# Two graph-attention layers: recurrence interleaved with statistics, roots by Newton steps, residual in per-column operations

### What does this kernel compute?

```python
x = _layernorm(x + L0(x, W, bias, att, ...))   # 4 heads, hyperbolic
x = _layernorm(x + L1(x, W, att_src, att_dst, bias))   # 1 head

# both layers, for the edges of one destination and a self loop:
ex  = exp(scores - smax[seg])
den = segment_sum(ex, seg)
out = segment_sum(ex / clip(den[seg], MIN_NORM) * x_j, seg)

# layer 0 then maps the rows back; the norm is a square root
n = clip(norm(u), MIN_NORM);  p = tanh(n) * u / n;  clip of |p| at MAX_NORM

# layernorm
(x - m) / sqrt(v + 1e-5)
```

### What does the change do?

- Powers leave GpSimd. VectorE computes both reciprocal roots with a guess from the bits and three Newton steps, whose small instructions alternate with those of the softmax of another chunk.
- The recurrence of chunk t-1 alternates, column by column, with the statistics (`bn_stats`, `bn_aggr`) of the older chunk.
- Layer 0: the scaling by the norm's factor leaves ScalarE; VectorE multiplies and adds the residual in one instruction for each column. The sum of squares is taken by ScalarE's accumulator, in 14 activations in place of one, and not by a reduction on VectorE.
- Layer 1: ScalarE scales the gathered rows (`ease`, 15 activations) in place of VectorE; the scaling of the self-loop rows leaves ScalarE, the product with the weights and two wide additions leave VectorE, and 28 per-column instructions come in their place. `ob` has two buffers for four. GpSimd's gathers wait for `joined` as well.
- ScalarE normalises at the end of a step.

The diff, cut to its core:

```diff
@@ gpsimd
+                                if not first:
+                                    pool.wait_ge(joined, lth(i, u - 4))
                             gated(pool, listed[u % 4], lfill(i, u, 4) * 48, gate)
                             ...
-                            gathers(u, range(0, 9))
-                        for u in step(part, t, LS):
-                            pool.wait_ge(varasked, lth(i, u))
-                            pool.tensor_tensor(rs[u % 2][:, :], ve[u % 2][:, :], g.mhalf[:, 0:K], ALU.pow
-                                               ).then_inc(scale, 1)
-                        ... (layer 0: one gather, the power of the norm) ...
-                            gathers(u, range(10 if first else 9, K))
+                            gathers(u, range(0, K))
@@ scalar
-                    nc.scalar.activation(sq[:, :, :], ob[u % 4][:, :, :], ACT.Square).then_inc(squared, 1)
-                def scale_rows(u): ...   # 14 activations
+                    for k in range(K):
+                        last = nc.scalar.activation(sq[:, k, :], ob[u % 4][:, k, :], ACT.Square,
+                                                    accum_out=ssq[u % 2][:, k:k + 1])
+                    last.then_inc(squared, 1)
+                def ease(u):
+                    act.wait_ge(raised, lth(i, u))
+                    for k in range(K1):
+                        last = nc.scalar.activation(r[u % 4][:, k, 0:D], r[u % 4][:, k, 0:D], ACT.Copy,
+                                                    scale=e[:, 0, k:k + 1])
+                    last.then_inc(eased, 1)
                     ...
+                        for u in step(part, t, 1):
+                            raise_scores(u)
+                            if not first:
+                                ease(u)
                         ... (lift in layer 0, copies, raise_merged, store_rows, tanh) ...
-                            for u in step(part, t, 1):
-                                scale_rows(u)
+                        for u in step(part, t, LS):
+                            normalise(u)
@@ vector
-                            v.wait_ge(scaled, lth(i, u))
+                            if first:
+                                for k in range(K):
+                                    own.mark(stt(o[:, k, :], o[:, k, :], nf[:, k:k + 1], xu[:, k, :], ALU.mult, ALU.add))
+                            else:
+                                own.link(tt(xu, xu, bias1, ALU.add))
-                                own.link(tt(x[u % 2][:, :, :], x[u % 2][:, :, :], se[u % 4][:, :, 0:D], ALU.add))
+                                for k in range(K):
+                                    own.mark(stt(xu[:, k, :], se[u % NS][:, k, 0:D], w[:, 1, k, 0:1], xu[:, k, :],
+                                                 ALU.mult, ALU.add))
+                                own.wait()
                                 v.sem_inc(lifted, 1)
-                            own.link(tt(o[:, :, :], o[:, :, :], x[u % 2][:, :, :], ALU.add))
-                            (bn_stats x14, bn_aggr x14, + EPS)
+                                for k in range(K):
+                                    own.mark(stt(o[:, k, :], r[u % 4][:, k + 1, 0:D], w[:, 0, k, 0:1], xu[:, k, :],
+                                                 ALU.mult, ALU.add))
                             own.wait()
+                            v.sem_inc(joined, 1)
                         ...
-                            for k in range(1, K1):
-                                own.link(stt(rr[:, k, 0:D], rr[:, k - 1, 0:D], f[:, 0, k:k + 1], rr[:, k, 0:D],
-                                             ALU.mult, ALU.add))
+                        for k in range(K):
+                            for u in body:
+                                own.wait(added)
+                                rr = r[u % 4]
+                                added = own.mark(stt(rr[:, k + 1, 0:D], rr[:, k, 0:D], fac[u % 4][:, 0, k + 1:k + 2],
+                                                     rr[:, k + 1, 0:D], ALU.mult, ALU.add))
+                            for u in tail:
+                                if not body:
+                                    own.wait()
+                                own.mark(nc.vector.bn_stats(st[:, k, :], ob[u % NO][:, k, :]))
+                                if k > 1:
+                                    own.mark(nc.vector.bn_aggr(mv[u % 2][:, k - 2, :], st[:, k - 2, :]))
+                        ...
+                        if rooting:
+                            asked_ = half_bits()      # bits = va >> 1
+                        ... m = max(...) of body ...
+                            asked_ = guess()          # root = ROOT_GUESS - bits
+                        ... e2 = ... of body, merged ...
+                            for _ in range(2):
+                                asked_ = square()     # rq = root * root
+                                asked_ = correct()    # rc = -0.5 * rq * va
+                                asked_ = refine()     # root = (rc + 1.5) * root
+                        ... den = ... of body, alternating with the third square, correct, refine ...
```

More of the change, by code:

```diff
@@ L1453, in phase_layer @@
         x = sb("x", [P, K, D])
-        ob = sb("ob", [P, K, D], nb=4)
+        ob = sb("ob", [P, K, D], nb=4 if first else 2)
+        NO = len(ob)
         origin = sb("origin", [P, K], I32) if first else None
@@ L1466, in phase_layer @@
         sq = one("sq", [P, K, D]) if first else None
-        nr = sb("nr", [P, 4, K])
+        NR = 2 if first else 1
+        va = one("va", [P, NR, K])
+        bits = one("bits", [P, NR, K], I32)
+        rq = one("rq", [P, NR, K])
+        rc = one("rc", [P, NR, K])
+        rt = sb("rt", [P, NR, K])
+        nm, nt, nf = [one(n, [P, K]) for n in ("nm", "nt", "nf")]
+        ssq = sb("ssq", [P, K])
         st = one("st", [P, K, 6])
         mv = sb("mv", [P, K, 2])
-        ve = sb("ve", [P, K])
-        rs = sb("rs", [P, K])
         sh = sb("sh", [P, K])
@@ L1527, in _ @@
                             if part == RUN:
-                                sp.wait_ge(mixed, lth(i, u - 4))
+                                sp.wait_ge(merged, lth(i, u - 4))
                             with nc.allow_non_contiguous_dma(reason="one word of each partition"):
@@ L1569, in _ @@
                 for i, part in lunits(pool):
-                    for t in lsteps(part, LS):
+                    for t in lsteps(part, 0):
                         for u in step(part, t, 0):
@@ L1645, in lift @@
                     act.wait_ge(lifted, lth(i, u))
-                    if not (part == FILL and u == 0):
-                        act.wait_ge(normasked, lth(i, u - 1))
-                    nc.scalar.activation(sq[:, :, :], ob[u % 4][:, :, :], ACT.Square).then_inc(squared, 1)
[L1650 to L1656, removed]
-                    for k in range(K):
-                        last = nc.scalar.activation(rows[:, k, 0:D], rows[:, k, 0:D], ACT.Copy, scale=by[:, k:k + 1])
-                    last.then_inc(scaled, 1)
+                    if not (part == FILL and u < 2):
+                        act.wait_ge(rooted, lth(i, u - 2))
+                    for k in range(K):
+                        last = nc.scalar.activation(sq[:, k, :], ob[u % 4][:, k, :], ACT.Square,
[7 more added lines that the diff above has]
+                    last.then_inc(eased, 1)
                 def normalise(u):
@@ L1666, in normalise @@
                     for k in range(K):
-                        last = nc.scalar.activation(xn[u % 2][:, k, :], ob[u % 4][:, k, :], ACT.Identity,
-                                                    bias=sh[u % 2][:, k:k + 1], scale=rs[u % 2][:, k:k + 1])
+                        last = nc.scalar.activation(xn[u % 2][:, k, :], ob[u % NO][:, k, :], ACT.Identity,
+                                                    bias=sh[u % 2][:, k:k + 1],
+                                                    scale=rt[(u + LS) % 2][:, 0, k:k + 1])
                     last.then_inc(normed, 1)
@@ L1704, in _ @@
                                 moved_half(u, 0)
[L1705 to L1709, removed]
                             for u in step(part, t, 1):
@@ L1715, in _ @@
                             for u in step(part, t, 2):
-                                scale_rows(u)
-                        else:
-                            for u in step(part, t, 1):
-                                raise_scores(u)
+                                act.wait_ge(rooted, lth(i, u))
+                                nc.scalar.activation(nt[:, :], nm[:, :], ACT.Tanh).then_inc(tanhed, 1)
+                        else:
                             for u in step(part, t, LO):
@@ L1727, in _ @@
                                                      ).then_inc(biased, 1)
-                            for u in step(part, t, LS):
-                                normalise(u)
                             for u in step(part, t, 1):
@@ L1795, in _ @@
```

(127 more changed lines are left out.)

62 lines of the change are left out of this document (13 added, 49 removed).

### Where does the old version spend its time?

One profiled execution on the slowest core, in us unless ns is written; L12 is line 12 of the kernel. 1 busy time (PEld: TensorE's weight loads), 2 busy tenths in 40 slices (PEclk: granted clock), 3 DMA queues, 4 the chain that ended last, 5 costly groups with the idle time before them and its releaser, 6 DMA issues. The chain is left out here.

```text
span 6741.6 us, 68071 instructions
## 1 busy us (share of the span) xinstructions
PE 4388.2 (65%) x15481; PEld 2582.1 (38%) x15481; DVE 5138.1 (76%) x11141; ACT 2708.0 (40%) x5265; POOL 3830.4 (57%) x3141
## 2 busy tenths in 40 slices
PE   0133310333323333369999999799999996999886
PEld 0023310222222222235555555455555553544443
DVE  5868876989947777747777777599999995777775
ACT  2347642555534445512222222133333333444443
POOL 0007776888828777544433441456666543777776
PEclk9567765655656666679999999899999998999998
DMA  4237764666635555434444443344444444666663
GB/s 82 72 72 192 193 163 125 195 204 191 195 108 189 175 199 195 155 119 137 136 135 138 141 136 122 107 137 142 137 138 135 138 133 128 192 182 182 182 182 111
DMA packets 784796, 1010.45 MB, mean 150 GB/s; under 512 B 110593, under 2 KB 621252, under 8 KB 783130
## 3 DMA queue, kind: packets, MB, share of 16 engines
q1 hardware_dynamic: 552242, 567.62, 28.5%
q0 software_dynamic: 96208, 213.87, 11.0%
q10 hardware_dynamic: 136080, 226.42, 9.7%
HBM read 652.65 MB, written 354.98 MB: 149 GB/s over the span
## 5 line engine op out<-in xcount | busy, mean ns | idle before, releaser
L2414 PE MATMUL r_pm<-r_hm,r_w 128*128 128x448 f32 x3584 | 1369.3, 540 | 1.8 <-DVE r_at L2610 1.8
L2369 POOL DMA_INDIRECT r_r<-hr,r_idx x784 | 1011.1, 1290 | 305.2 <-issue 214.0
L2564 DVE SCALAR_TENSOR_TENSOR r_hm<-r_types,r_ht 128x896 f32<-128x896 f32 x896 | 1039.1, 1195 | 139.0 <-PE r_pm L2414 101.3
L2414 PEld LDWEIGHTS r_pm<-r_hm,r_w 128*128 128x128 f32 x3584 | 674.2, 191 | 629.2 <-issue 616.4
L1629 PE MATMUL y_pt<-ident,y_xn 128*128 128x128 f32 x784 | 180.1, 421 | 877.0 <-ACT y_xn L1667 525.9
L1154 POOL DMA_INDIRECT own0s<-q_r,place_i x392 | 394.2, 1006 | 551.7 <-DVEq L1380 439.9
L1564 POOL DMA_INDIRECT y_r<-own,y_idx x392 | 502.8, 1283 | 113.3 <-issue 112.8
L1564 POOL DMA_INDIRECT y_r<-t,y_idx x392 | 473.8, 1209 | 116.4 <-issue 116.4
L1629 PEld LDWEIGHTS y_pt<-ident,y_xn 128*128 128x128 f32 x784 | 159.0, 225 | 890.6 <-ACT y_xn L1667 533.3
L2757 POOL DMA_INDIRECT out<-f_xn,f_odx x392 | 416.4, 1062 | 128.1 <-issue 119.1
L2749 POOL DMA_INDIRECT f_r<-x,f_idx x392 | 391.5, 999 | 143.3 <-issue 118.3
(11 more groups left out here) (534 smaller groups left out, 10403.5 us busy)
## 6 DMA issues: line engine op xcount, KB each, us to landing
r_lines<-lin SPq DMA_DIRECT2D x112, 896.0 KB, 6.2
f_lines<-lin SPq DMA_DIRECT2D x56, 1344.0 KB
states<-y_r SPq DMA_DIRECT2D x56, 952.0 KB, 7.0
x<-y_xn ACTq DMA_DIRECT2D x56, 896.0 KB, 3.8
r_types<-lin SPq DMA_DIRECT2D x112, 448.0 KB, 4.0
y_se<-own0s SPq DMA_DIRECT2D x28, 959.0 KB, 6.3
own<-q_r SPq DMA_DIRECT2D x98, 266.0 KB, 5.4
t<-y_tr ACTq DMA_DIRECT2D x28, 924.0 KB, 5.6
```

The lines of the kernel that those rows point to most:

```text
L2369: pool.indirect_dma_start(out=r[u % 4][:, q, :], out_offset=None, in_=g.hr[n], in_offset=bass.IndirectOffsetOnAxis(ap=idx[u % 4][:, q:q + ...
L2414: last = mm(pm[:, a, 0:HALF], w[:, k, :], hm[:, k, a * HALF:(a + 1) * HALF], start=(k == 0), stop=(k == TYPES - 1))
L2564: nc.vector.scalar_tensor_tensor(hm[:, k, :], types[u % 2][:, 0, :], float(k), ht[u % 2][:, :], ALU.is_equal, ALU.mult).then_inc(masked, 1)
```

### What were the times without the change?

| what | value |
|---|---|
| median of 3 executions | 6747.12 us (6746.89 to 6749.86) |
| profiled execution, its own time | 6743.37 us |
| its span in the profile | 6741.6 us |
| DVE / POOL / ACT / PE busy over the span | 76% / 57% / 40% / 65% |
| layer 0, 1200 to 1800 us, busy: DVE / POOL / ACT | 544.4 / 498.8 / 348.2 us |
| layer 1, 2100 to 2700 us, busy: DVE / POOL / ACT | 452.9 / 449.4 / 296.5 us |
| granted TensorE clock in these stretches | 0.58 to 0.65 |
| chunks in each of these stretches | 20 |
| gathers of layer 0 start | 1055.2 to 1855.6 us |
| gathers of layer 1 start | 1993.3 to 2805.4 us |

### What happened to the run time?

New time over old: 0.9825, so faster.

| what | before | after |
|---|---|---|
| median | 6747.01 us | 6629.77 us (6628.36 to 6630.57) |
| ratio | | 0.9825, interval 0.9812 to 0.9837 |
| profiled span | 6741.6 us | 6628.6 us |
| DVE / POOL / ACT busy | 5138 / 3830 / 2708 us | 5109 / 3522 / 2670 us |
| layer 0, first to last chunk of VectorE | 1074.3 to 1863.9 us | 1074.1 to 1846.4 us |

The change is worth 117.2 us: about 17 in layer 0 and 101 in layer 1, by the two profiles. VectorE's instructions grew from 11,141 to 12,778, its busy time fell by 29 us.

What follows compares the result with a forecast made beforehand. After the change VectorE was to bound layer 0 and ScalarE layer 1. Savings of 70 and 126 us, less some 10 for filling and draining, gave 6747 - 186 = 6561, say 6563 us, between 6505 and 6640.

Steps and rivals of the forecast that it cites:

- 70 us were forecast for layer 0: Layer 0's saving over 28 chunks, each going from 29.7 to 27.2 us.
- 126 for layer 1: Layer 1's saving over 28 chunks, each going from 30.0 to 25.5 us.
- the idle time of VectorE: Layer 1 before the change: about 7 us per chunk, in a loop said to be closed through GpSimd.
- a relay through GpSimd's power and the last gathers: Layer 1's loop: VectorE's statistics, GpSimd's power (4.47 us), last five gathers, their landing, then VectorE's next chunk.
- 27.9 to 27.0 us: VectorE's layer 0 chunk: 27.9 + 1.9 - 1.8 - 2.1 (reduction) + 1.5 (Newton steps) - 0.4 = 27.
- the 27.9 for busy time and short gaps: Starting term of VectorE's layer 0 sum; its busy time was read as 27.2 of 30 us.
- VectorE's 24 us: Layer 1 chunk: minus 8.2 (wide operations, scaling), plus 7.9, minus 1.8 (interleaving), plus 1.5 (Newton steps), about 24.
- Its fixed order: ScalarE in layer 1: 20.4 from xt's copy through DMA issue after normalise, exponent 0.3, 15 scalings 4.6, together 25.3 us.
- the 25.5 us of the forecast: Layer 1's chunk time, taken from ScalarE ending last at 25.3 us against VectorE's 24.
- GpSimd's period: Without the powers, 15 gathers x 1.3 us plus stretching, 20 to 24 us, no longer ending last.
- The way to the other side: VectorE waits for scalings (4.6), ScalarE for merged exponents: 31 us in both layers, time 6800; chance of slower 0.03.

### Why was the prediction right in direction and too large in size?

**The main cause of the outcome.** Three of four chunks of layer 1 became 4.8 us shorter on VectorE (28.3 to 23.5 us), which makes about 100 of the 117 us; layer 0's became 0.8 us shorter (28.9 to 28.1). Every fourth chunk, at which the loop jumps back, became no shorter (36.1 and 36.7 us in layer 1), because VectorE's wait for code there grew from 8 to 13 us, and in layer 0 from 3.5 to 5.2. With both layers written out without a loop the changed kernel took 6544.3 us, 85.5 less, and the old one 6688.3, 58.7 less: without the jumps the change is worth 144 us.

The forecast of 6563 us added up chunks without jumps, so it is to be held against 6544.3 us. What it missed is the 85.5 us that the jumps cost in the changed kernel; its other terms together made the time 19 us too long. By layers, 70 us were forecast for layer 0 and 17 came, 126 for layer 1 and 101 came.

**The step that failed: the idle time of VectorE.** The prediction read an idle time of "about 7 us per chunk" in layer 1 as a relay through GpSimd's power and the last gathers, and took it as removed. In the trace of before, 2.0 of these 7.4 us belong to the jump (8 us once in four chunks), 2.2 to the wait for the power, 0.7 to the wait for ScalarE's scaling of the self-loop rows, and the rest to gaps of at most 0.5 us each. At the start of the other three chunks VectorE waited 0.4 to 0.5 us, and only once in twenty chunks for a gather. The row with the 8 us said "issue", that is, no instruction had released it, and the last gather of that chunk had been issued 12 us ahead of the restart. The group of instructions over 600 us gave only the sum. So the forecast saved 28 times what three of four chunks could save, and saw no new cost at the jump.

**Layer 0.** The sum forecast 27.9 to 27.0 us; 28.9 to 28.1 was measured in the chunks without a jump. The difference was right and the level 1 us too low: the 27.9 for busy time and short gaps was a term too small. The larger mistake was to subtract the new sum, which has no jumps, from the old mean of 29.7, which has them. 2.5 us a chunk were forecast, 0.6 came (17 us in 28 chunks). Taken apart, the alternation gives 1.9 us here, and all the rest together costs 1.1: with recurrence and statistics one behind the other layer 0 ran at 30.0 us, slower than before the change.

**Layer 1.** VectorE's 24 us were right (23.3 to 23.7). ScalarE was forecast to end last with 25.3. Its fixed order was read rightly and its length 1.4 us too long: without a loop it waited for VectorE nowhere, took 23.9 us a chunk, and VectorE waited 1 us a chunk for its scaling. The forecast took the transposes of `hf` at 2.73 us; in the chunk read after the change they took 1.75, which is most of the difference. With the loop VectorE ends last, because each of its jumps sets it back: it waits for ScalarE's scaling only 1.4 us in four chunks, and with the statistics behind the recurrence each chunk grew by 2.1 us, all that VectorE got longer. That the 25.5 us of the forecast lie close to the measured mean of 25.9 is luck: chunks without a jump took 23.5 us, and those with one 36.4. Of the 4.8 us, the alternation gives 2.1, by the run with the statistics behind the recurrence; the wait for the power gave 2.2 by the trace of before; the remainder of wide operations against per-column ones, Newton steps and the wait for ScalarE's old scaling is some 0.5. Its parts were not measured apart.

**GpSimd's period.** Forecast at 20 to 24 us and off the path: it was, with 1.09 us a gather and idle time at each chunk in layer 1. But "the powers leave GpSimd" is not a saving by itself. With the powers put back into the changed order the kernel took 7068.5 us, because the statistics, which alternate with the recurrence, are ready 17 us (layer 0) and 20 us (layer 1) into the chunk, where they were ready about 8.5 us and 12 to 13 us into it before the change. So with the power between the ninth and the tenth gather the alternation does not pay, and with Newton steps it does; whether another place for the power would do is open.

**The way to the other side.** It was told as VectorE and ScalarE waiting for each other's results. In the trace VectorE sat idle 5.5 us in all of 550 ahead of the instruction that needs the scaled rows, 2.3 of them for ScalarE. ScalarE waited 38.9 us for what the merged exponents need, but VectorE, which ends last there, did not wait for it in turn. So it was no danger.

**The code fetch, by its rows.** At the turn of layer 1 VectorE's branch ended at 2373.3 us, the first instruction packet came at 2378.6, a second at 2383.7, and work went on at 2385.8; between the packets VectorE ran the loop's first two instructions and nothing else. Before the change one packet came in the gap, 5.3 us after the branch. Moving the loop's head by five idle memsets brought the turn chunk from 36.7 to 31.8 us and the kernel to 6610.9; cutting 1.7 MB a chunk of bulk transfers brought the first packet from 5 us to 0.6, and the kernel to 6596.7 (two memsets that it needed moved the loop's head as well). That is what the theory of a packet behind bulk transfers foretold for the first packet.

### What carries over to other kernels?

Subtract the starts of successive rounds before working with a mean: a cost that comes once per loop turn looks like a small idle time of every round (here 8 us in four chunks looked like 2.0 a chunk), and the shorter rounds of this change did not remove it: it grew to 13 us. An idle time put down to "issue" at a loop's first instruction is a candidate for a code fetch; a fuller unroll, a loop head at another place, or lighter DMA traffic at the turn tells (here they took 85.5, 19 and 33 us off the changed kernel, the last with the head moved as well). Where a linked chain of small operations takes longer than the same operations without links (here 0.39 us each against 0.27), put another chunk's operations between its links (here worth 1.9 to 2.1 us a chunk), and then see that nothing downstream depends on the results that come later by that.

### What did the runs show of the hardware?

- After a jump, VectorE's next counted instruction began 2.1 to 2.5 us after the start of the last instruction packet of 8 KB, in all ten turns of each of the two kernels. The first packet came 0.9 to 1.0 us after the branch where the DMA engines were 0.00 to 0.04 busy until then (layer 0, before), 2.6 to 2.7 us where they were 0.95 to 0.98 busy (layer 0, after), and 5.2 to 6.2 us in layer 1 of both kernels, where they were 0.84 to 1.00 busy. So it came 1.6 to 5.2 us later in the turns with busy engines than in those with idle ones, and the busy share alone does not tell how much later.
- Five instructions ahead of layer 1's loop shortened VectorE's idle stretch at its five turns from 12.7 to 13.6 us to 8.4 to 8.9. Without them VectorE ran the loop's first two instructions between two packets that came 5.1 to 5.7 us apart; with them the two came 0.3 to 1.3 us apart.
- A per-column `scalar_tensor_tensor` costs 0.27 us without a link (3.77 us for 14, L1791) and 0.39 with one (5.45 us for 14, in the run with the statistics behind the recurrence); a `bn_stats` and a `bn_aggr` fit behind it for 0.52 in all (from 1510.33 to 1510.85 us, after). After the change, 77 gathers with no counted instruction of VectorE under way took 0.94 to 0.97 us, those that ran wholly beside the recurrence and the statistics 0.94 to 1.06, and 36 beside the per-column operations on layer 1's self-loop rows (L1796) 0.94 to 0.95, while those beside a wide `tensor_tensor` took up to 2.76. The per-column form is not free of such stretching: beside the 14 operations that join the rows in layer 1 (L1801), with no wide operation under way, 15 gathers took 1.5 to 2.3 us, and 27 others 0.94 to 1.03. One of the 15, after the change; it ended 0.8 us after the last of the operations:

```profile
2286.42 3.77 DVE L1801 SCALAR_TENSOR_TENSOR y_ob<-y_r,y_e,y_x 128x128 f32<-128x128 f32 x14
2288.68 2.32 POOL L1566 DMA_INDIRECT y_r<-t,y_idx  x1 [0.30 <-issue]
```

What sets these apart from the others was not found.
- With ScalarE's accumulator output, 14 squares of one column each took 4.2 us (1504.28 to 1508.49 us, after), their starts 0.29 us apart, the reads of 0.19 us overlapped; the 14 scalings of one column each without it, before, took 4.20 (L1658, from 1500.12 us). So no added time is seen.
